# Eight-head attention: a third pair of buffers for the transposed exponentials, a loop over six units, and x kept in DRAM meanwhile

### Which function is being tuned?

```python
def gat_layer(x, graph, W, b):
    h = x @ W
    s = jnp.einsum('bnd,bmd->bnm', h, h) * graph
    s = jnp.where(s == 0.0, NEG_INF, s)
    a = jax.nn.softmax(s, axis=2)
    return jnp.einsum('bnm,bmd->bnd', a, h) + b
heads = jax.vmap(lambda W, b: gat_layer(flow_x, graph, W, b))(Wh, bh)
...
x = jax.nn.leaky_relu(cat, negative_slope=0.01)
out = gat_layer(x, graph, W_out, b_out)
return jax.nn.leaky_relu(out, negative_slope=0.01)
...
x = _layernorm(x + _L1_gnn_ref(...), axis=-1)
```

### Which lines change?

`EH` and `EL` get three buffers each instead of two, used in turn by halves, so that the transposes of a half wait for the product three halves back instead of two. Since the buffer and the parity of a unit repeat together after six units, the loop body holds six units instead of two, and the loop has ten passes instead of thirty. To make room on chip, the ring `Z` of the heads is laid over `X`; the preparation stores `X` to a DRAM tensor, and the first block of the output layer loads it back. Each of the two blocks waits for its transfer. The other engines' unit functions take the unit's number modulo six, `k`, from which they derive `q = k % 2`.

```diff
@@ l1_prepare
+        parked = m.sem("l1p_parked")
...
+            @block.sync
+            def _(sp):
+                sp.dma_start(st["x_parked"].rearrange("p (t b f) -> p t b f", b=B, f=D), X[:, :, :, :]).then_inc(parked, 16)
+                sp.wait_ge(parked, 16)
@@ l1_heads
-        Z = m.sb("Z1", [P, RING, N])
+        Z = st["Z"]
...
-        EH = [m.sb(f"EH{k}", [P, NT, HALF], F16) for k in range(2)]
-        EL = [m.sb(f"EL{k}", [P, NT, HALF], F16) for k in range(2)]
+        EH = [m.sb(f"EH{k}", [P, NT, HALF], F16) for k in range(3)]
+        EL = [m.sb(f"EL{k}", [P, NT, HALF], F16) for k in range(3)]
...
-            with eng.Fori(1, U // 2 - 1) as i:
-                unit(2 * i, 0)
-                unit(2 * i + 1, 1)
-            unit(U - 2, 0)
-            unit(U - 1, 1, last=True)
+            with eng.Fori(0, (U - 4) // 6) as i:
+                for k in range(6):
+                    unit(6 * i + 2 + k, (k + 2) % 6)
+            unit(U - 2, (U - 2) % 6)
+            unit(U - 1, (U - 1) % 6, last=True)
+
+        def turned_into(k, half):
+            return (2 * k + half) % 3
...
-                def turn(u, t, first=False):
+                def turn(u, k, t, first=False, second=False):
                     g, half, r = NT * u + t, t // 4, t % 4
-                    if r == 0 and not (first and half == 0):
-                        if not first:
-                            sp.wait_ge(S["o_ps"], 2 * u + half - 1)
-                            apart(sp, c)
+                    to = turned_into(k, half)
+                    if r == 0 and not first and not (second and half == 0):
+                        sp.wait_ge(S["o_ps"], 2 * u + half - 2)
+                        apart(sp, c)
                     sp.wait_ge(S["hi"], g + 1)
                     apart(sp, c)
-                    sp.dma_start_transpose(EH[half][:, :, cols(r)], Hn[:, r, :]).then_inc(hi_turned[r], 16)
+                    sp.dma_start_transpose(EH[to][:, :, cols(r)], Hn[:, r, :]).then_inc(hi_turned[r], 16)
                     sp.wait_ge(S["lo"], g + 1)
                     apart(sp, c)
-                    sp.dma_start_transpose(EL[half][:, :, cols(r)], Ln[:, r, :]).then_inc(lo_turned[r], 16)
+                    sp.dma_start_transpose(EL[to][:, :, cols(r)], Ln[:, r, :]).then_inc(lo_turned[r], 16)
...
-                def attend(u, half, j0):
+                def attend(u, k, half, j0):
 
                     b, _ = bh(u)
+                    e = turned_into(k, half)
                     for j in range(j0, j0 + 4):
-                        pe.matmul(psA[:, :], XP[:, j, b, :], EH[half][:, j, :], start=(j == 0), stop=False)
-                        last = pe.matmul(psA[:, :], XP[:, j, b, :], EL[half][:, j, :], start=False, stop=(j == NT - 1))
+                        pe.matmul(psA[:, :], XP[:, j, b, :], EH[e][:, j, :], start=(j == 0), stop=False)
+                        last = pe.matmul(psA[:, :], XP[:, j, b, :], EL[e][:, j, :], start=False, stop=(j == NT - 1))
@@ l1_output, first block
+            @block.sync
+            def _(sp):
+                sp.dma_start(X[:, :, :, :], x_parked.rearrange("p (t b f) -> p t b f", b=B, f=D)).then_inc(x_back, 16)
+                sp.wait_ge(x_back, 16)
@@ layer1
+        x_parked = nc.dram_tensor("x_parked", [P, NT * B * D], F32).ap()
...
+            st = dict(c, H2=H2, x_parked=x_parked, Z=X[:, :, :, :].rearrange("p (k t) b f -> p k (t b f)", k=4), XT1=mi.sb("XT1", [P, B, N], F16), XT2=mi.sb("XT2", [P, B, N], F16),
```

More of the change, by code:

```diff
@@ L1336, in _, with unit @@
             def _(sp):
-                def turn(u, t, first=False):
+                def turn(u, k, t, first=False, second=False):
                     g, half, r = NT * u + t, t // 4, t % 4
-                    if r == 0 and not (first and half == 0):
-                        if not first:
-                            sp.wait_ge(S["o_ps"], 2 * u + half - 1)
-                            apart(sp, c)
+                    to = turned_into(k, half)
+                    if r == 0 and not first and not (second and half == 0):
+                        sp.wait_ge(S["o_ps"], 2 * u + half - 2)
+                        apart(sp, c)
                     sp.wait_ge(S["hi"], g + 1)
                     apart(sp, c)
-                    sp.dma_start_transpose(EH[half][:, :, cols(r)], Hn[:, r, :]).then_inc(hi_turned[r], 16)
+                    sp.dma_start_transpose(EH[to][:, :, cols(r)], Hn[:, r, :]).then_inc(hi_turned[r], 16)
                     sp.wait_ge(S["lo"], g + 1)
                     apart(sp, c)
-                    sp.dma_start_transpose(EL[half][:, :, cols(r)], Ln[:, r, :]).then_inc(lo_turned[r], 16)
-                def unit(u, q, first=False, second=False, last=False):
+                    sp.dma_start_transpose(EL[to][:, :, cols(r)], Ln[:, r, :]).then_inc(lo_turned[r], 16)
+                def unit(u, k, first=False, second=False, last=False):
+                    q = k % 2
                     for t in range(NT):
-                        turn(u, t, first)
+                        turn(u, k, t, first, second)
                 phases(sp, unit)
@@ L1456, in times_wout, with behind @@
                     last.then_inc(S["h2_ps"], 1)
-                def behind(u, q, t, first=False, second=False):
+                def behind(u, k, t, first=False, second=False):
+                    q = k % 2
                     if first:
@@ L1468, in behind @@
                         turned(u - 1, 1)
-                        attend(u - 1, 1, 0)
+                        attend(u - 1, (k - 1) % 6, 1, 0)
                     if t == 3:
-                        attend(u - 1, 1, 4)
+                        attend(u - 1, (k - 1) % 6, 1, 4)
                     if t == 4:
@@ L1484, in unit @@
                             scores(*new)
-                        behind(u, q, t, first, second)
+                        behind(u, k, t, first, second)
                         if not last:
@@ L1494, in unit @@
                             turned(u, 0, first)
-                            attend(u, 0, 0)
+                            attend(u, k, 0, 0)
                         if t == 7:
-                            attend(u, 0, 4)
+                            attend(u, k, 0, 4)
                 g_product(0)
@@ L1505, in _ @@
                 for t in range(NT):
-                    behind(U, 0, t)
+                    behind(U, U % 6, t)
                 times_wout(2 * U - 1, 1)
@@ L1669, in _, with l1_output @@
                 add_h2(2 * U - 1, U - 1, 1)
-def l1_output(nc, c, X, H2, bout):
+def l1_output(nc, c, X, H2, bout, x_parked):
     with ExitStack() as ctx:
@@ L1683, in l1_output @@
         with nc.Block() as block:
-            absd, part_max, all_max, step = (m.sem(k) for k in ("absd", "part_max", "all_max", "scale_step"))
+            absd, part_max, all_max, step, x_back = (m.sem(k) for k in ("absd", "part_max", "all_max", "scale_step", "x_back"))
+            @block.sync
+            def _(sp):
+                sp.dma_start(X[:, :, :, :], x_parked.rearrange("p (t b f) -> p t b f", b=B, f=D)).then_inc(x_back, 16)
+                sp.wait_ge(x_back, 16)
             @block.scalar
@@ L2019, in layer1 @@
         H2 = m.sb("H2", [P, NT, B, D])
+        x_parked = nc.dram_tensor("x_parked", [P, NT * B * D], F32).ap()
         with ExitStack() as inner:
             mi = Mem(nc, inner)
-            st = dict(c, H2=H2, XT1=mi.sb("XT1", [P, B, N], F16), XT2=mi.sb("XT2", [P, B, N], F16),
+            st = dict(c, H2=H2, x_parked=x_parked, Z=X[:, :, :, :].rearrange("p (k t) b f -> p k (t b f)", k=4), XT1=mi.sb("XT1", [P, B, N], F16), XT2=mi.sb("XT2", [P, B, N], F16),
                       XP=mi.sb("XP", [P, NT, B, 2 * D], F16), M12=mi.sb("M12", [P, HEADS, D], F16),
@@ L2026, in layer1 @@
             l1_heads(nc, c, st)
-        l1_output(nc, c, X, H2, w["l1"]["bout"])
+        l1_output(nc, c, X, H2, w["l1"]["bout"], x_parked)
 def layer2_weights(m, w):
```

### What did one profiled run look like?

The page is one execution under the profiler, slowest core; times in us unless marked ns, Lnnn a source line. Parts: engine busy times, 40 slices in busy tenths (PEclk is TensorE's granted clock), DMA queues, the critical chain, the costliest instruction groups (busy, mean ns, idle before and its releaser), DMA issues. The chain is left out here.

```text
span 3138.6 us, 55707 instructions
## 1 busy us (share of the span) xinstructions
PE 2562.4 (82%) x14130; PEld 1266.1 (40%) x14130; DVE 2494.1 (79%) x4175; ACT 2306.8 (73%) x3003; POOL 2029.7 (65%) x1120
## 2 busy tenths in 40 slices
PE   6856666666848999999999999999996887695785
PEld 4411111111434555555555555555553554353231
DVE  5689999999677888888888888888885898434895
ACT  1578888888548888888888888888885776221664
POOL 2379999999637777777777777777774001101786
PEclk9989999999959999999999999999998999796898
DMA  6187787878329999999999999999996000001000
GB/s 197 43 197 210 210 209 207 209 207 211 91 37 181 182 183 184 183 183 183 184 183 183 184 183 182 182 184 183 183 184 113 1 0 1 29 1 45 7 4 27
DMA packets 1147508, 435.36 MB, mean 139 GB/s; under 512 B 1106608, under 2 KB 1109808, under 8 KB 1146288
## 3 DMA queue, kind: packets, MB, share of 16 engines
q1 hardware_dynamic: 1147440, 434.52, 65.4%
HBM read 155.43 MB, written 6.29 MB: 52 GB/s over the span
## 5 line engine op out<-in xcount | busy, mean ns | idle before, releaser
L1364 POOL TENSOR_TENSOR Ln<-Z,Hn 128x1024 f16<-128x1024 f32 x512 | 1093.3, 2135 | 352.9 <-ACT Hn L1524 351.4
L1573 DVE CUSTOM_DVE_ANT_0 Z<-psS,neg 128x1024 f32<-128x1024 f32 x512 | 625.3, 1221 | 179.8 <-PE psS L1409 153.9
L1514 ACT ACTIVATE Z<-Z,nb,TS 128x1024 f32<-128x1024 f32 x512 | 630.5, 1232 | 129.6 <-DVE nb L1583 128.2
L845 POOL TENSOR_TENSOR X<-elu,cc 128x1024 f32<-128x1024 f32 x256 | 601.8, 2373 | 50.0 <-DVE elu L905 25.7
L1524 ACT ACTIVATE Hn<-Z 128x1024 f16<-128x1024 f32 x512 | 541.2, 1057 | 55.9 <-ACT Z L1514 42.3
L1409 PE MATMUL psS<-XT,GT 128*128 (+1 forms) x2048 | 530.5, 382 | 3.8 <-DVE mx L1573 1.6
L1425 PE MATMUL psAtt<-EH,XP 128*128 128x512 f16 x1024 | 391.6, 382 | 62.1 <-DMA EL<-Ln 60.7
L1426 PE MATMUL psAtt<-EL,XP 128*128 128x512 f16 x1024 | 391.0, 382 | 0.0
L926 ACT ACTIVATE elu<-v,aggP 128x1024 f32<-128x1024 f32 x256 | 294.0, 1149 | 77.6 <-DVE v L897 73.1
L860 PE MATMUL psB<-BS,SEL 128*128 (+1 forms) x512 | 162.4, 400 | 219.0 <-DVE v L897 212.2
L897 DVE SCALAR_TENSOR_TENSOR v<-hT,aggP,psB 128x1024 f32<-128x1024 f32 x256 | 325.5, 1271 | 12.5 <-PE psB L860 11.9
(11 more groups left out here) (341 smaller groups left out, 4444.9 us busy)
## 6 DMA issues: line engine op xcount, KB each, us to landing
cc<-coef_rows SPq DMA_DIRECT2D x512, 256.0 KB, 4.1
EH<-Hn SPq DMA_TRANSPOSE x512, 3.3
EL<-Ln SPq DMA_TRANSPOSE x512, 3.3
adjT<-in_adjT SPq DMA_DIRECT2D x4, 1024.0 KB, 12.1
adjn<-in_adj SPq DMA_DIRECT2D x8, 512.0 KB, 5.9
X<-in_x SPq DMA_DIRECT2D x2, 2048.0 KB, 9.8
gP<-in_xT SPq DMA_DIRECT2D x8, 256.0 KB, 5.3
adjT<-adjH SPq DMA_DIRECT2D x1, 2048.0 KB
```

Of the source, the lines that this page charges most:

```text
L845: pool.tensor_tensor(out=y[:, k, :], in0=el[:, k, :], in1=cc[:, k, :], op=ALU.mult)\
L1364: pool.tensor_tensor(out=Ln[:, r, :], in0=Z[:, r, :], in1=Hn[:, r, :], op=ALU.subtract)\
L1514: act.activation(Z[:, r, :], Z[:, r, :], ACT.Exp, bias=nb[:, r:r + 1], scale=TS[q][:, 0:1], accum_out=rs[q][:, t:t + 1]).then_inc(S["exps" ...
L1573: dve.tensor_tensor_reduce(out=Z[:, r, :], in0=psS[t % 2][:, :], in1=neg[:, t, :], scale=1.0, scalar=LOWEST, op0=ALU.add, op1=ALU.max, acc ...
```

### What were the times without the change?

| | |
|---|---|
| median of three runs | 3141.8 us (3138.12 to 3143.94) |
| profiled execution, its own time | 3140.36 us |
| its span | 3138.6 us |
| TensorE, VectorE, ScalarE, GpSimd busy, share of the span | 82%, 79%, 73%, 65% |
| the same in the heads, 1100 to 2300 us | 95%, 83%, 88%, 77% |
| share of the DMA engines in that stretch | 96%, 183 GB/s |
| transposing DMAs, all from the sync queue | 512 `EH<-Hn` and 512 `EL<-Ln`, 3.3 us from issue to landing |
| load of x at the kernel's start, 2048 KB | 9.8 us to landing |

### Faster or slower?

New time over old: 1.0228, so slower.

The changed kernel takes 3212.47 us (3212.01 to 3215.92) against 3141.91 us before: ratio 1.0228, 95% interval 1.0211 to 1.0246. It is 71 us slower. The profiled span is 3210.3 us against 3138.6 us.

A forecast was written before the change was run, and what follows sets the result against it. The prediction took the sync queue's issuing of transposing DMAs to bound the heads; -11 us from fewer loop edges plus 3.5 us for parking x gave -7.5 us, about 3134 us, range 3122 to 3150.

The forecast's parts named there:

- The pacemaker: In the eight heads, the sync queue's transposing DMA issues pace the loop: sixteen pairs fill 44.8 of 45.82 us between edges.
- The third buffer: In the heads, it loosens a wait for a free buffer that is already over; expected gain nothing.
- The loop edges: On the sync queue in the heads, 20 edges fewer at 0.5 to 0.6 us each, gaining 10 to 12 us.
- Parking x: Store hidden beside the preparation; load back lengthens the output layer's first block, 8.2 us, by about 3 to 4 us.
- The size of the code: Loop bodies three times as long on every engine; no term in the sum, only a possible stall at 10 edges.
- the strongest way to the other side: In the heads, each of 10 loop edges stalls the queue or TensorE 2 us more: +20 us, about 3154; slower, 0.17.

### Why was the prediction wrong?

The forecast was 3134 us, a gain of some 7 us; the kernel took 3212.5 us, 71 us more than before. The forecast named the right pacemaker and sized the small terms nearly right, but its sum had no term for fetching the longer loop bodies, and they decide the outcome.

- **The pacemaker, right.** The prediction said that the sync queue's back-to-back issues of transposing DMAs set the pace of the heads. In the traces of every run the queue's time from first to last issue moves with the kernel's, to within some 7 us: with 16 KB data packets added beside the transposes it grew by 32 us against 512-byte ones, and the kernel's time by 32 us.
- **The third buffer, no gain, as forecast, though seen only beside the longer bodies.** The prediction said that the wait it loosens is already over. In the trace before, between 1100 and 2300 us, the queue has no wait for any engine on record. With the six-unit body alone, with two buffers, the kernel took 3207.7 us; with the third buffer and parking as well, 3212.5 us. Parking alone costs 2.2 us, which leaves about +2.5 us for the third buffer, within the 3 to 4 us by which the runs of one kernel differ among themselves. A third buffer with the two-unit body on TensorE was not run.
- **The loop edges, the mechanism and the price of an edge right, the gain half of it.** The prediction wanted 10 to 12 us from 20 edges less, at 0.5 to 0.6 us each. The long gaps at the edges shrank by 11 us net, but the other gaps grew by about 4 us. With the six-unit body on all engines but TensorE, the idle time between the queue's issues fell by 7.2 us and the kernel by 5.0 us (3136.2 against 3141.2 us); on all engines, that idle time fell by 10.3 us (182.5 to 172.2), hidden under the loss.
- **Parking x, right.** Predicted 3 to 4 us in the block that loads x back: it grew from 8.2 to 11.9 us. The store stayed hidden: the first transpose of the heads is issued at 932.0 us, 931.4 before.
- **The size of the code, the step that failed.** The prediction put longer bodies at nothing in its sum and mentioned them only as the strongest way to the other side, as a stall of 2 us at each of ten edges, +20 us and 3154 us, with a chance of 0.17 for a slower outcome and a range that ended at 3150. The cost is not one stall at the edge. It comes about ten times a pass, as a DMA packet of 16 KB with TensorE's next instructions, three of them within some 10 us before an edge and the others 11 to 23 us apart all through the body. Each costs some 0.7 us, about 7 us a pass and 69 us in all.

**The main cause, shown.** TensorE's six-unit body is fetched anew in each pass. With the six-unit body on TensorE alone, and nothing else changed, the kernel took 3209.9 us instead of 3141.2 (+68.6 us, ratio 1.0216, 1.0199 to 1.0233), and between 1000 and 2350 us, within the heads, 93 instruction packets of 16 KB crossed the DMA engines, where the two-unit body had 1. That is ten for each pass of about 145 us, some 160 KB. In that stretch of that kernel the queue's issues that start within 3 us of such a packet, 330 of 893, take 67.8 us beyond the mean issue before (1.253 us each), 0.73 us for each packet; the other 563 together take 0.5 us beyond it. All 80 issues of over 1.55 us are among the 330; before there was one. The queue, which has no slack, never gets the time back: 69.9 of the 72.0 us that it takes longer are in the issues, 2.1 between them.

The Trainium skill, "Runtime: NRT & Kernel Launch", section "Instruction fetch mechanics", says that TensorE has an instruction memory of 128 KiB and the other engines 32 KiB, refilled in blocks of 16 KiB by a DMA queue of the engine's own. TensorE's part agrees: the packets are of 16 KB on a queue that carries no other engine's, and a body of some 160 KB was fetched anew while a third of it (an estimate of 53 KB, from those 160) was not. The other engines' part differs in the traces: their packets are of 8 KB, and all four engines' stand on one queue, q14. The same section calls crossing a block's boundary "mostly hidden", and there the measurement decides otherwise: 0.7 us of the kernel's time for each of TensorE's blocks.

**Why a fetch costs this much, in part open.** That DMA packets next to the transposes lengthen the queue's issues is shown by data packets of 16 KB: 128 of them, which no engine needed, cost 32 us against the same number of 512-byte ones. But that is 0.25 us each, which would explain 96 x 0.25 = 24 of the 68.6 us. What differs in the traces is how long the transposes stop: with a TensorE fetch the traffic all but stops for 1.15 us (median), with a data packet for 0.25 us. That the longer stop makes the higher cost is likely, not shown, as the length of the stop doesn't order all cases: 98 fetches of 8 KB for the other engines, with a stop of 0.50 us each, added only 2.2 us to the queue's issues. What makes all engines stop was not tried.

TensorE also loses time of its own. In the changed kernel it waits 2.9 us for instructions at an edge, and its granted clock was 0.97 on average between 1100 and 2300 us, 1.00 before. That this is not how the queue lost its time is on record: in that stretch the queue waited 1.2 us in all for another engine, and the issues that got longer lie near the fetches all through the body. What TensorE's loss would cost if the stops were gone is open.

### What carries over to other kernels?

A loop body has a price in instruction memory. Before a body is lengthened, on TensorE above all, look in the view of the DMA queues for instruction packets in the loop: next to none, as with the two-unit body here, means that it stays resident. Where one queue of transposing DMAs paces the loop without slack, code that TensorE fetches anew costs time through that queue, whatever TensorE itself loses. And a buffer added for a wait that the timeline shows to be over bought nothing; here it came with a longer body, which cost 66 to 69 us.

### What did the runs show of the hardware?

- TensorE's instructions come on one queue (q8, 16 KB packets, about 1 us each), those of the other engines on another (q14, 8 KB, about 0.31 us). The two kernels with the six-unit body on TensorE alone and on all others separate them: 93 and 2 packets, then 1 and 98.
- During a 16 KB fetch the transposing traffic all but stops (1 to 17 GB/s for 1.2 us in the stretch shown); the throughput then rises to 273 to 289 GB/s for a few tenths of a microsecond, against about 190 before the stop. So the DMA engines could move more than they did, though their busy share was 96% before the change; that the issues set the pace fits this.
- The length of a transposing DMA's issue on the queue is not fixed: 1.23 to 1.28 us for nine in ten of them before, about 2 us and at most 2.7 us near a TensorE fetch.
- A plain DMA packet of 16 KB beside the transposes costs 0.25 us, one of 512 bytes nothing measurable: 128 of them, with x parked, took 2.7 us more than the kernel before, and parking alone 2.2 us more.
- A loop's edge on the sync queue costs about 0.6 us: an idle gap of 0.76 us instead of 0.16.
